# Masks of turned tiles: widened by a converting transfer on GpSimd's queue, with six places, instead of by ACT with two and five

## The chip, the cores and the metric

One Trainium2 chip, one core. The metric is the device time of one execution in microseconds (us). The median of 3 runs of the kernel before is 657.21 us (657.04 to 657.77). The engines are called PE (matrix products), DVE (vector), ACT (scalar, activations), POOL or GpSimd, and SP, which only issues transfers here. The core has 16 DMA engines, which all queues share.

## The reference

Two graph layers over 4096 nodes with 128 features and a 0/1 adjacency matrix of 4096 x 4096.

```python
h = relu(layernorm(x));  H = h @ W.T + b
e = leaky_relu(adj * (H @ a_s) + adj * (H @ a_r).T, 0.2)
x = x + softmax(where(adj > 0, e, -9e15), axis=1) @ H            # layer 0

h = relu(layernorm(x));  deg = clip(adj.sum(1), 1);  dis = deg ** -0.5
diffusion = (dis[:, None] * adj * dis[None, :]) @ h - h
sim = h @ h.T / (norm[:, None] * norm[None, :])                  # symmetric
attn = softmax(beta * sim * adj, axis=1)
x = x + diffusion + sigmoid(alpha) * (attn @ h - h)              # layer 1
```

The change touches only the last part, the masked softmax of `sim` and its product with h. Where `adj` is 0 the exponential is that of 0, so the kernel computes (exp(beta*sim) - 1) * adj against h, and adds the sum of all rows of h once.

## The kernel before

**Tiles.** The adjacency matrix, turned, is kept in SBUF as bytes (`adj8`): 128 tiles, each 128 sources by 1024 targets. Chunk c (0 to 3) is one block of 1024 targets and t (0 to 31) one block of 128 sources; tile n = 32c + t. The phases before the one in question load and convert the tiles, compute layer 0, count degrees and do the diffusion. The last phase starts at about 345 us. It makes 128 steps, one for each tile, in the order of a list (`STEPS`) written at the head of the program.

**Three kinds of step.** `sim` is symmetric, so a block of 1024 x 1024 of its exponentials off the diagonal is made once and turned for the other side.
- P, plain (32 steps): PE makes the tile of `sim` (`cosine`, L972), ACT the exponential (`expo`, L746), DVE takes 1 off and multiplies by the mask (L1382), ACT writes the high half as f16 (`y_high`, L752), DVE the low half (L1389).
- S, made and stored (48 steps): the same exponential, but it is split before the mask (ACT `u_high` L762, DVE `u_low` L1395), stored to DRAM by GpSimd (`store_u`, L538, 512 KB), and DVE multiplies both halves by a mask in f16 (L1407). Those masks come from DRAM, where they were widened in advance, into three places (`load_mask`, L533).
- X, turned (48 steps): no product and no exponential. SP brings the stored block back as a turned tile (`dma_start_transpose`, L433, 512 KB) into four, later eight places. DVE multiplies it by the mask (`mask_x`, L1416), which must be in f16 as well: it is the tile of `adj8`, widened from one byte to two. In the kernel before ACT does that (`widen_edges`, L771).

Every step ends on PE with 24 products of 128 columns (`weigh`, L985 to L988), which add to sums in PSUM. The masked tile `yp` has two places, so DVE and ACT wait for PE (`y_used`) and PE for them (`y_whole`).

**Order.** Chunk 0 has S and P steps, in chunk 1 about every fourth step is an X step, in chunk 2 every second, in chunk 3 three of four (eight P steps, 24 X steps, and the last three steps are X). PE works three `cosine` steps ahead of `weigh`. On ACT the widenings stand behind the exponential and the splitting of the step before the X steps they serve. The place of a widened mask is one of two in chunks 1 and 2, one of five in chunk 3; ACT waits until the X step that used it before is multiplied (`y_whole`). At the change from one chunk to the next ACT copies the eight sums out of PSUM (`keep_sums`, L781), behind those widenings, and PE may begin the new chunk's sums only after it (`sums_kept`).

**Queues.** GpSimd's queue (q0) carries the stores and mask loads, in the order in which GpSimd issues them; SP's (q1) the transposes and the outputs. A transpose is issued when the tile that had its place is multiplied, eight X steps before (L428 and the lines around it).

Of the kernel before, what the change touches and what calls it, by code (L numbers as in the profile page):

```python
# [23 lines left out]
F16 = mybir.dt.float16  # L24
# [28 lines left out]
def gat_then_cosine_diffusion(nc, x, adjT, WT, params, out):  # L53
# [26 lines left out]
    with ExitStack() as ctx:  # L80
# [47 lines left out]
        def flat(ap):  # L128
            return ap.rearrange("p a b -> p (a b)")
# [108 lines left out]
        X_BUFFER = [o % FEW if o < MANY else o % X_BUFFERS for o in range(len(X_STEPS))]  # L238
        XM_BUFFER = [st.o % (2 if st.c < C - 1 else 5) for st in X_STEPS]
        X_USE = [X_BUFFER[:o + 1].count(b) for o, b in enumerate(X_BUFFER)]  # L240

        def as_half(n, width):
            return flat(adj8[:, n:n + width, :]).bitcast(F16)
# [25 lines left out]
        def xmask(o):  # L269
            k = XM_BUFFER[o]  # L270
            return flat(degs[:, :, :]).bitcast(F16) if k == 0 else as_half((T - 2, R + 16, R + 18, R + 20)[k - 1], 2)

# [82 lines left out]
        umask_loaded = [sem(f"umask_loaded{k}") for k in range(MASKS)]  # L355
        xmask_ready = sem("xmask_ready")
        x_turned = [sem(f"x_turned{k}") for k in range(X_BUFFERS)]
# [85 lines left out]
        def _(pool):  # L443
# [99 lines left out]
            for k, st in enumerate(S_STEPS[R::4]):  # L543
                wait(pool, masks_widened, 16 * k)
                pool.dma_start(masks16[st.o - R:st.o - R + 4], at[st.c, st.t:st.t + 4]).then_inc(masks_widened, 16)
                if k == 3:
                    for hf in range(2):
# [3 lines left out]
                                   at[st.c, st.t:st.t + R].rearrange("t p i -> p t i")).then_inc(masks_loaded, 16)  # L551
            for st in S_STEPS:
                store_u(st)
# [7 lines left out]
        def _(act):  # L561
# [202 lines left out]

            def widen_edges(st):

                if before(XM_BUFFER, st.o) is not None:
                    act.wait_ge(y_whole, X_STEPS[before(XM_BUFFER, st.o)].s + 1)
                elif XM_BUFFER[st.o] >= 2:
                    act.wait_ge(y_whole, S_STEPS[-1].s + 1)  # L770
                nc.scalar.activation(xmask(st.o), adj8[:, st.n, :], ACT.Copy).then_inc(xmask_ready, 1)  # L771

            def keep_sums(c):
# [10 lines left out]
            for st in STEPS:  # L784
# [5 lines left out]
                if st.kind == "S":  # L790
                    u_high(st)
                for follower in takewhile(lambda a: a.kind == "X", STEPS[st.s + 1:]):
                    widen_edges(follower)
                if st.z >= 1 and st.c >= 1 and Z_STEPS[st.z - 1].s == st.c * T:
# [232 lines left out]
        def _(dve):  # L1027
# [383 lines left out]
            def mask_x(st):  # L1411

                wait(dve, y_used, st.s - 1)
                dve.wait_ge(x_turned[X_BUFFER[st.o]], 16 * X_USE[st.o])
                dve.wait_ge(xmask_ready, st.o + 1)
                nc.vector.tensor_tensor(yp[:, st.s % 2, :, :], xbuf(st.o),  # L1416
# [102 lines left out]
```

## Time and profile before

| | |
|---|---|
| median of 3 runs | 657.21 us (657.04 to 657.77) |
| profiled execution | 656.69 us, span 654.9 us, mean granted clock 0.985 |
| PE busy | 615.8 us, 94% of the span |
| DVE busy | 526.9 us, 80% |
| ACT busy | 331.0 us, 51% |
| GpSimd busy | 249.9 us, 38% |
| q0 (GpSimd's transfers) | 65.02 MB, 57.1% of the 16 engines' span |
| q1 (SP's transfers) | 31.80 MB, 27.4% |

The span runs from the first to the last instruction on the core; the time of the execution has 1.8 us more around it. "Busy" adds up the time in which an engine works; "idle before" in a row is how long it stood still ahead of an instruction, and the name behind the arrow is what released it. PEclk is PE's granted clock as a share of full speed. The DMA share is the mean over 16 engines of the time of their packets; packets overlap, so it can pass 1. MB are those written.

### The profile page before, as it was taken

Reading aid. Unit: us, or ns where it says so; the run is one execution under the profiler, and the core shown is the slowest. Engines: PE = TensorE matmul, PEld = TensorE weight load, DVE = VectorE, ACT = ScalarE, POOL = GpSimd, SP = SyncE. Lnnn points to the kernel's source line nnn. Section 1 sums busy time; section 2 is a strip of 40 time slices with the busy share of each in tenths; the row PEclk is TensorE's granted clock in tenths of the full one; section 3 lists DMA queues with packets and bytes.
Section 4 is the critical chain, followed back from the end, with each engine's and each line's share of the span. In section 5 each row is a group of like instructions: output and inputs, shape, how many; then the busy total and the mean of one; then the engine's idle time right before and its main releaser. Section 6 shows DMA issues by size and latency. Waiting matters only on the chain. (4 is left out here: it accounts for less than half of the span.)

```text
span 654.9 us, 18566 instructions
## 1 busy us (share of the span) xinstructions
PE 615.8 (94%) x8009; PEld 531.9 (81%) x8009; DVE 526.9 (80%) x717; ACT 331.0 (51%) x550; POOL 249.9 (38%) x266
## 2 busy tenths in 40 slices
PE   7999999999999995999997999998999899988984
PEld 6799899999999983888884776776777678768884
DVE  6889999999999948342426988888998799877986
ACT  3560213242541352021106788888876986775760
POOL 4889978598695140000002204554430131000000
PEclk9999999999999997999998999999999999998999
DMA  6974999999993015889987677999993599997992
GB/s 153 106 70 33 106 108 106 105 87 99 97 88 35 2 17 95 147 125 168 147 132 174 189 129 219 295 292 234 329 309 63 105 319 224 199 218 142 206 229 72
DMA packets 151095, 97.83 MB, mean 149 GB/s; under 512 B 111344, under 2 KB 136048, under 8 KB 151024
## 3 DMA queue, kind: packets, MB, share of 16 engines
q0 software_dynamic: 33840, 65.02, 57.1%
q1 hardware_dynamic: 117184, 31.80, 27.4%
q8 instruction: 53, 0.87, 0.5%
q14 instruction: 18, 0.15, 0.1%
HBM read 105.19 MB, written 37.75 MB: 218 GB/s over the span
## 5 line engine op out<-in xcount | busy, mean ns | idle before, releaser
L985 PE MATMUL ps<-cbuf,stage 128*128 128x129 f16 x1008 | 179.6, 221 | 13.7 <-DVE stage L1389 6.1
L987 PE MATMUL ps<-cbuf,stage 128*128 128x128 f16 x1008 | 179.4, 223 | 0.0
L988 PE MATMUL ps<-cbuf,stage 128*128 128x129 f16 x1008 | 179.1, 220 | 0.0
L985 PEld LDWEIGHTS ps<-cbuf,stage 128*128 128x128 f16 x1008 | 97.7, 97 | 32.4 <-DVE stage L1389 13.3
L944 PE MATMUL ps<-stage,adj 128*128 128x256 f16 x1024 | 114.7, 276 | 8.2 <-DVE res L1294 8.1
L883 PE MATMUL ps<-gbuf,wt 128*128 (+1 forms) x688 | 121.0, 219 | 0.8 <-DVE wt L1199 0.8
L886 PE MATMUL ps<-gbuf,wt 128*128 (+1 forms) x688 | 121.1, 223 | 0.0
L888 PE MATMUL ps<-gbuf,wt 128*128 (+1 forms) x688 | 120.9, 218 | 0.0
L972 PE MATMUL ps<-gbuf 128*128 128x512 f16 x480 | 117.9, 382 | 2.1 <-DVE res L1294 1.1
L944 PEld LDWEIGHTS ps<-stage,adj 128*128 128x128 fp8e5 x1024 | 101.3, 99 | 21.3 <-DVE res L1294 8.4
L1199 DVE SCALAR_TENSOR_TENSOR wt<-ps,disd,adj 128x1024 f32<-128x1024 f32 x86 | 109.1, 1281 | 5.3 <-ACT ps L631 0.7
L987 PEld LDWEIGHTS ps<-cbuf,stage 128*128 128x128 f16 x1008 | 98.6, 98 | 5.9 <-issue 0.3
L988 PEld LDWEIGHTS ps<-cbuf,stage 128*128 128x128 f16 x1008 | 100.5, 100 | 0.0
L538 POOL DMA_DIRECT2D scratch<-adj x48 | 43.1, 897 | 125.7 <-DVE adj L1395 125.7
L746 ACT ACTIVATE wt<-ps,sc 128x1024 f32<-128x1024 f32 x54 | 64.7, 1198 | 34.7 <-DVE sc L1467 23.6
L972 PEld LDWEIGHTS ps<-gbuf 128*128 128x128 f16 x480 | 43.8, 98 | 41.7 <-ACT wt L746 1.7
L496 POOL TENSOR_TENSOR degs<-degs,adj 128x512 int32<-128x512 int32 x56 | 73.1, 1305 | 1.7
L888 PEld LDWEIGHTS ps<-gbuf,wt 128*128 128x128 f16 x688 | 68.5, 100 | 0.0
L883 PEld LDWEIGHTS ps<-gbuf,wt 128*128 128x128 f16 x688 | 66.6, 97 | 0.9 <-issue 0.9
L886 PEld LDWEIGHTS ps<-gbuf,wt 128*128 128x128 f16 x688 | 67.0, 97 | 0.0
L883 PE MATMUL ps<-gbuf,stage 128*128 (+1 forms) x336 | 60.1, 219 | 1.1 <-DVE stage L1199 1.1
L886 PE MATMUL ps<-gbuf,stage 128*128 (+1 forms) x336 | 60.1, 223 | 0.0
(169 smaller groups left out, 1108.6 us busy)
## 6 DMA issues: line engine op xcount, KB each, us to landing
scratch<-adj POOLq DMA_DIRECT2D x48, 512.0 KB, 5.1
adj<-adjT POOLq DMA_DIRECT2D x64, 256.0 KB, 9.1
masks<-adjT POOLq DMA_DIRECT2D x10, 1024.0 KB, 8.9
adj<-masks POOLq DMA_DIRECT2D x40, 256.0 KB, 4.9
res<-x SPq DMA_DIRECT2D x4, 512.0 KB, 6.7
adj<-adjT POOLq DMA_DIRECT2D x1, 2048.0 KB, 14.1
out<-res SPq DMA_DIRECT2D x3, 512.0 KB, 5.2
adj<-scratch SPq DMA_TRANSPOSE x48, 5.6
```

The lines of the kernel that those rows point to most:

```text
L496: nc.gpsimd.tensor_tensor(degw, before, adj_words[:, 2 * m:2 * m + 2, :], ALU.add).then_inc(count_step, 1)
L538: pool.dma_start(scratch[st.c, :, st.t * P:(st.t + 1) * P, :].rearrange("r p i -> p r i"), ubuf(st.o).rearrange("p r k i -> p r (k i)")).t ...
L746: nc.scalar.activation(qbuf(z), area(z % 2), ACT.Exp, bias=col(C_NB), scale=col(C_BSC)).then_inc(q_ready, 1)
L883: pe.matmul(acc(fb, r, A), high[:, w], G[:, 0:A], start=t == 0 and isinstance(k0, int) and r % BK == 0, stop=False, skip_group_check=True)
L886: pe.matmul(acc(fb, r, A), high[:, w], G[:, A:2 * A], start=False, stop=False, skip_group_check=True)
L888: mm = pe.matmul(acc(fb, r, A), low[:, w], G[:, 0:A], start=False, stop=False, skip_group_check=True)
L944: mm = pe.matmul(ps[:, D_BANKS[hf][r // 2], (r % 2) * 2 * D:(r % 2 + 1) * 2 * D], edges[:, r * P:(r + 1) * P], dh[:, t, :, :].rearrange("p ...
L972: mm = pe.matmul(ps[:, 2 * (z % 2) + f, :], hnT[:, a, st.t * P:(st.t + 1) * P], hnT[:, b, st.c * CW + f * 512:st.c * CW + (f + 1) * 512], ...
L985: pe.matmul(acc(4, r, A), hi, hp[:, st.t, 0:A], start=first and r % BK == 0, stop=False, skip_group_check=True)
L987: pe.matmul(acc(4, r, D), hi, hp[:, st.t, A:A + D], start=False, stop=False, skip_group_check=True)
L988: mm = pe.matmul(acc(4, r, A), lo, hp[:, st.t, 0:A], start=False, stop=False, skip_group_check=True)
L1199: nc.vector.scalar_tensor_tensor(out=weights(n), in0=cbp, scalar=disd[:, t:t + 1], in1=adj8[:, n, :], op0=ALU.max, op1=ALU.mult).then_inc( ...
```

## The change

ACT no longer widens the masks of X tiles. GpSimd issues a transfer from SBUF to SBUF instead, which reads the byte tile of `adj8` (128 x 1024 bytes) and writes it as f16 (256 KB). There are six places for the result in all chunks: the first two as before, the other four where tiles 88 to 95 of `adj8` lay, which nothing reads any more at that time. Each place has a semaphore of its own. The first six transfers are issued behind the eighth store and its mask load; at every X step from the second on, the transfer for the X step five further on is issued, behind a wait until the X step before the current one is multiplied.

```diff
-        XM_BUFFER = [st.o % (2 if st.c < C - 1 else 5) for st in X_STEPS]
+        XMASKS = 6
+        XM_BUFFER = [st.o % XMASKS for st in X_STEPS]
...
-            return flat(degs[:, :, :]).bitcast(F16) if k == 0 else as_half((T - 2, R + 16, R + 18, R + 20)[k - 1], 2)
+            if k == 0:
+                return flat(degs[:, :, :]).bitcast(F16)
+            return as_half(T - 2 if k == 1 else 2 * T + 3 * R + 2 * (k - 2), 2)
...
-            for st in S_STEPS:
+            def widen_edges(st):
+
+                if st.o >= XMASKS:
+                    pool.wait_ge(y_whole, X_STEPS[st.o - XMASKS].s + 1)
+                pool.dma_start(xmask(st.o), adj8[:, st.n, :]).then_inc(xmask_ready[XM_BUFFER[st.o]], 16)
+
+            for st in STEPS:
+                if st.s == R:
+                    for follower in X_STEPS[0:XMASKS]:
+                        widen_edges(follower)
+                if st.kind == "X" and st.o + XMASKS - 1 < len(X_STEPS) and st.o >= 1:
+                    widen_edges(X_STEPS[st.o + XMASKS - 1])
+                if st.kind != "S":
+                    continue
                 store_u(st)
...
-            def widen_edges(st):
-
-                if before(XM_BUFFER, st.o) is not None:
-                    act.wait_ge(y_whole, X_STEPS[before(XM_BUFFER, st.o)].s + 1)
-                elif XM_BUFFER[st.o] >= 2:
-                    act.wait_ge(y_whole, S_STEPS[-1].s + 1)
-                nc.scalar.activation(xmask(st.o), adj8[:, st.n, :], ACT.Copy).then_inc(xmask_ready, 1)
...
-                for follower in takewhile(lambda a: a.kind == "X", STEPS[st.s + 1:]):
-                    widen_edges(follower)
...
-                dve.wait_ge(xmask_ready, st.o + 1)
+                dve.wait_ge(xmask_ready[XM_BUFFER[st.o]], 16 * (st.o // XMASKS + 1))
```

On ACT, at the change from chunk 2 to chunk 3, this stood before (L746 the exponential, L752 the high half, L771 a widening, L781 a copy of sums):

```order
L771 ACTIVATE adj<-adj 128x1024 [waits y_whole]
L771 ACTIVATE degs<-adj 128x1024 [waits y_whole]
L771 ACTIVATE adj<-adj 128x1024 [waits y_whole]
L746 ACTIVATE wt<-ps,sc 128x1024 [waits y_whole,z_ready]
L752 ACTIVATE stage<-wt 128x1024 [waits y_used,y_ready]
L771 ACTIVATE adj<-adj 128x1024 [waits y_whole] x3
L781 ACTIVATE stage<-ps 128x387 [waits sums_ready,out_ready]
L781 ACTIVATE stage<-ps 128x387 [waits sums_ready]
```

And this stands there now (L761 the exponential, L767 the high half, L788 a copy of sums):

```order
L761 ACTIVATE wt<-ps,sc 128x1024 [waits y_whole,z_ready]
L767 ACTIVATE stage<-wt 128x1024 [waits y_used,y_ready]
L788 ACTIVATE stage<-ps 128x387 [waits sums_ready,out_ready]
L788 ACTIVATE stage<-ps 128x387 [waits sums_ready]
L788 ACTIVATE stage<-ps 128x258 [waits y_used]
```

The six widenings around the exponential are gone, and the copies of sums follow the high half directly.

On GpSimd, at the last stores, in the first half of chunk 2, this stood before (L538 a store, L533 a mask load):

```order
L533 DMA adj<-masks 128x1024 [waits y_whole]
L538 DMA scratch<-adj 128x8x256 [waits ulo_ready]
L533 DMA adj<-masks 128x1024 [waits y_whole]
L538 DMA scratch<-adj 128x8x256 [waits ulo_ready] x2
L80 UNCONDITIONAL_BRANCH
```

And now (L540 a store, L535 a mask load, L558 a widening transfer):

```order
L535 DMA adj<-masks 128x1024 [waits y_whole]
L558 DMA degs<-adj 128x1024 [waits y_whole]
L540 DMA scratch<-adj 128x8x256 [waits ulo_ready]
L558 DMA adj<-adj 128x1024 [waits y_whole]
L540 DMA scratch<-adj 128x8x256 [waits ulo_ready]
L558 DMA adj<-adj 128x1024 [waits y_whole] x4
L558 DMA degs<-adj 128x1024 [waits y_whole]
L558 DMA adj<-adj 128x1024 [waits y_whole] x5
L558 DMA degs<-adj 128x1024 [waits y_whole]
```

Between two stores there now stands a widening with a wait of its own, and behind the last store there are further widenings, where GpSimd had nothing left to do.

## Rows read from the trace of the kernel before

**Rows 1.** The page, busy us (share of the span) and instructions of each engine.
```profile
PE 615.8 (94%) x8009; PEld 531.9 (81%) x8009; DVE 526.9 (80%) x717; ACT 331.0 (51%) x550; POOL 249.9 (38%) x266
```

**Rows 2.** Groups by line, ACT, 436 to 655 us: busy, mean ns, idle before.
```profile
L771 ACT ACTIVATE adj<-adj 128x1024 f16<-128x1024 uint8 x31 | 32.1, 1046 | 7.5 <-DVE stage L1416 7.5
L771 ACT ACTIVATE degs<-adj 128x1024 f16<-128x1024 uint8 x17 | 17.8, 1045 | 4.0 <-DVE stage L1416 4.0
```

**Rows 3.** Waits, 400 to 655 us: us in total, times, longest.
```profile
ACT stage L752 <- PE ps L988: 29.2, 18, 4.2
```

**Rows 4.** Windows: length; PE, PEld, DVE, ACT, POOL busy; PEclk, DMA share, GB/s.
```profile
436.00:450.00 14.00, 12.35 (x138) 8.75 (x137) 10.76 (x10) 12.77 (x14) 7.15 (x10) 1.00 0.85 255
508.00:520.00 12.00, 10.32 (x127) 7.70 (x125) 9.06 (x8) 11.56 (x14) 1.46 (x2) 1.00 0.41 89
580.00:592.00 12.00, 7.92 (x95) 5.97 (x93) 6.58 (x6) 10.57 (x13) 0.00 (x0) 0.94 0.96 198
590.80:594.20 3.40, 3.25 (x33) 3.27 (x34) 0.46 (x1) 1.77 (x4) 0.00 (x0) 0.54 0.76 159
```

**Rows 5.** Timeline of ACT, change to chunk 3: start, us, what, idle before.
```profile
583.60 1.06 ACT L771 ACTIVATE adj<-adj 128x1024 f16<-128x1024 uint8 x1 [0.60 <-DVE stage L1416]
586.60 1.99 ACT L771 ACTIVATE adj<-adj 128x1024 f16<-128x1024 uint8 x2
589.37 1.06 ACT L771 ACTIVATE adj<-adj 128x1024 f16<-128x1024 uint8 x1 [0.78 <-DVE stage L1416]
590.34 0.86 ACT L781 ACTIVATE stage<-ps 128x387 f32<-128x387 f32 x2
```

**Rows 6.** Timeline of PE, the same change.
```profile
585.81 0.39 PE L972 MATMUL ps<-gbuf 128*128 128x512 f16 x1 [0.40 <-ACT wt L746]
...
590.96 0.27 PE L985 MATMUL ps<-cbuf,stage 128*128 128x129 f16 x1 [3.68 <-ACT stage L781]
```

**Rows 7.** Windows, two more.
```profile
556.00:568.00 12.00, 12.00 (x160) 9.50 (x158) 10.37 (x10) 8.99 (x10) 0.00 (x0) 1.00 1.21 207
592.00:604.00 12.00, 11.70 (x166) 10.44 (x165) 9.82 (x11) 5.67 (x6) 0.00 (x0) 0.92 0.72 134
```

**Rows 8.** DMA queues in 60:200, then 522:545 (two), then 562:585: packets, MB, share.
```profile
q0 software_dynamic: 14137, 13.63, 108.6%
...
q1 hardware_dynamic: 10911, 2.75, 68.7%
q0 software_dynamic: 1123, 3.94, 43.5%
...
q1 hardware_dynamic: 19629, 4.94, 117.2%
```

**Rows 9.** Transposes of SP: issue and landing, around 548, then 631 us.
```profile
544.61 3.41 SPq L433 DMA_TRANSPOSE adj<-scratch  x1
DMA to landing us min/median/max: 9.4/10.2/10.9
...
631.73 2.19 SPq L433 DMA_TRANSPOSE adj<-scratch  x1
DMA to landing us min/median/max: 4.3/5.3/6.4
```

**Rows 10.** Timeline of DVE, two X products.
```profile
557.75 1.22 DVE L1416 TENSOR_TENSOR stage<-adj 128x2048 f16<-128x2048 f16 x1
...
644.77 1.23 DVE L1416 TENSOR_TENSOR stage<-adj 128x2048 f16<-128x2048 f16 x1 [0.16 <-PE ps L988]
```

**Rows 11.** Timeline of GpSimd, ninth store and the mask load behind it.
```profile
395.67 0.91 POOL L538 DMA_DIRECT2D scratch<-adj  x1 [23.75 <-DVE adj L1395]
396.57 0.57 POOL L533 DMA_DIRECT2D adj<-masks  x1
```

**Rows 12.** The page, DMA issues: KB each, median us to landing.
```profile
adj<-masks POOLq DMA_DIRECT2D x40, 256.0 KB, 4.9
adj<-scratch SPq DMA_TRANSPOSE x48, 5.6
```

More of the change, by code:

```diff
@@ L15 @@
 from contextlib import ExitStack
-from itertools import takewhile
 import concourse.bass as bass
@@ L355, in gat_then_cosine_diffusion @@
         umask_loaded = [sem(f"umask_loaded{k}") for k in range(MASKS)]
-        xmask_ready = sem("xmask_ready")
+        xmask_ready = [sem(f"xmask_ready{k}") for k in range(XMASKS)]
         x_turned = [sem(f"x_turned{k}") for k in range(X_BUFFERS)]
```

## The prediction, made before the changed kernel was run

> **What bounds the kernel now.** The page comes first: PE is busy for 615.8 of 654.9 us and ACT for 331.0 [rows 1], so work taken from ACT pays only where PE stands still for ACT. The grouped lines give what is taken away: two groups of widenings on L771, 31 and 17, at 1.05 us each, 49.9 us of ACT's time [rows 2]. The waits after 400 us say what ACT itself waits for: above all for PE, 29.2 us ahead of L752 [rows 3]. So ACT is mostly ahead of PE, and most of the 49.9 us stands in gaps that stay.
>
> The windows of PE show the exceptions. PE stands still for 1.65 us in 436 to 450, 1.68 us in 508 to 520 and 4.08 us in 580 to 592 [rows 4]. These are the three changes of chunk. The last is read off ACT's timeline: the widening at 583.60 waits for a place and holds the exponential for step 100 behind it, two widenings run from 586.60, one more waits for its place until 589.37, and only after it do the sums of chunk 2 leave PSUM (L781, 590.34) [rows 5]. PE had waited 0.40 us for the exponential and 3.68 us for the sums [rows 6]. Its granted clock is then 0.54 from 590.8 to 594.2 [rows 4], close to the 1.2 GHz level, after it had stood still.
>
> Then the view that the change moves load to, the DMA engines. Their share is 1.21 in 556 to 568, and only 0.96 and 0.72 in the two windows from 580 to 604 [rows 4, 7]. The share sums the times of packets that overlap, so it passes 1; about 1.2 is what it shows here when the engines never rest. Nearly all of it is the transposed tiles: 117.2% between 562 and 585, with nothing from GpSimd [rows 8]. PE is the bound, but the DMA engines are the next one, close behind, from 518 us on.
>
> **The DMA prices.** A transposed tile is 0.524 MB. Between 562 and 585 the queue moved 4.94 MB, 9.4 tiles in 23 us, 2.44 us each [rows 8]. Beside stores and mask loads, 522 to 545, the transposes moved 2.75 MB (5.24 tiles, 12.8 us by that price), which leaves 10.2 us for 3.94 MB of GpSimd's queue [rows 8]: 386 GB/s, so 0.68 us for 262 KB. The two costs add up; the engines had no spare room there.
>
> **What is added.** 48 transfers that read 128 KB and write 256 KB of SBUF. No row shows a widening transfer, so it is bounded. Upper end: the casting loads at 60 to 200 us are 52 pairs of tiles, 13.63 MB in 140 us [rows 8], 2.69 us per 256 rows of 1024 elements; if an engine needs so long per row whatever its bytes, 128 rows cost 1.35 us. Those loads read four bytes for each one written, 389 GB/s on the wider side, which is the same rate as 386 above; so the wider side's bytes explain both rows, and by them 262 KB cost 0.68 us. Lower end: only the 131 KB read count, or the new packets slip in beside the transposes, 0.34 us. I take 0.68, the value on which two rows agree.
>
> The Trainium skill (DMA: Bandwidth & Descriptors, "Issuing engines are not separate DMA queues") says that DMAs started by different engines run on the same 16 DMA engines and interleave; the trace agrees, since transposes that land in 4.3 us alone needed up to 10.9 us beside GpSimd's stores. The same page ("Anatomy of one DMA") puts the variable part at bytes over 436 GB/s, 0.60 us here; with that the sum below would be 3.7 us instead of 6.6.
>
> **The sum.** The engines run without rest from 518 us, about X step 63, where the transposes of chunk 2 begin. The widenings issued from there on are those of X tiles 12 to 47, since GpSimd asks for the sixth place ahead: 36 x 0.68 = 24.5 us of engine time. The twelve before it fall where DMA has rest: six are asked for ahead of chunk 1, in a pause of GpSimd's queue, six in chunk 1, where only one step in four or so is an X step.
> Against the 24.5 us stands the room that is left. First the idle share: (1 - 0.96/1.2) x 12 = 2.4 us and (1 - 0.72/1.2) x 12 = 4.8 us, together 7.2 us [rows 4, 7]. Second the cushion at the end: the last transpose is issued at 631.73 and lands 4.3 us later [rows 9], 636.0, and its tile is read at 644.77 [rows 10]: 8.7 us. 24.5 - 7.2 - 8.7 = 8.6 us by which the last tile is late.
>
> Before that stretch ACT gives something back: the widening inside the change to chunk 1 and the two inside the change to chunk 2 go, and with them part of the 1.65 and 1.68 us that PE stood still. I take 0.8 + 1.2 = 2.0 us, about 60% of the two, since the copies of sums and the exponentials there stay. The change to chunk 3 would give 3.68 + 0.40 us of waiting (4.1) and about 1.6 us of clock (3.4 us at 0.54 would be 1.8 at full). It lies inside the stretch that DMA now sets: whoever reads tiles sooner only waits sooner for the next. I count it at nothing, and at 5.7 us where DMA stays hidden.
> Sum: 8.6 - 2.0 = +6.6 us. Against the profiled execution's 656.7 us that is 663.3; the median of the runs before is 0.5 us above that execution, so the forecast for the median is 663.8 us.
>
> Where it should first be late: chunk 2. Eight transposes are issued between 518 and 555, in a stretch that already has one store, one mask load and one transpose for every two steps; 8 x 0.68 = 5.4 us are added, and the thinnest cushion there is 2.2 us (of the two transposes issued around 548 the one of 544.61 is that of 10.9 us, so it landed at 555.5, and is read at 557.75) [rows 9, 10]. So some 3 us of the loss fall there, and the rest from the middle of chunk 3 on, where from 590.96 to 644.77 us [rows 6, 10] 24 X tiles are read, one in 2.24 us, and each asks for 2.44 + 0.68 = 3.12 us.
>
> **What costs nothing.** GpSimd's issue: it has only stores and mask loads after 400 us, 0.91 and 0.57 us [rows 11]; another 48 x 0.57 = 27 us fit its pauses. The first six widenings stand behind the eighth store and ahead of the ninth, where it waits 23.75 us for DVE [rows 11]. The later ones wait on the mask product of the X step before, which has run before the S step whose store is queued behind them, so no store is held; in chunk 3 nothing is queued behind but the next widening. If such a wait did hold a store, ACT's next splitting would wait for the buffer's store. The masks themselves come five X steps ahead, some 11 us in chunk 3, against 4.9 us for a mask to land [rows 12]; they are not what is late. DVE's instructions and PE's are the same.
>
> **The rivals.**
> B, hidden: a widening costs 0.34 us or less. 36 x 0.34 = 12.2 us is under the room of 15.9 us, and chunk 2 is late by at most 8 x 0.34 - 2.2 = 0.5 us. Then all of ACT's relief counts: 2.0 + 5.7 - 0.5 = 7.2 us, 650.0 us. For it speaks that short pieces of the trace mix both queues at well over 289 GB/s; against it, that the price of 2.44 + 0.68 us holds over all 23 us of 522 to 545. It decides from 0.44 us a widening down (36 x 0.44 = 15.9).
> C, dear rows: a row's conversion costs what a 4 KB row costs, 1.35 us. 48.6 - 15.9 - 2.0 = +30.7 us, 687.9 us. For it: every converting transfer in the trace moved 1024 elements a row in the same time, whether to one or two bytes. Against it: plain stores go at that rate as well.
> D, the change doesn't pay and doesn't cost: DMA is late by just what ACT gives back in chunk 3 as well, or PE's waits in the changes of chunk turn out to hang on the exponentials. 656 to 658.5 us.
> **How the numbers follow.** A, the forecast (0.5 to 1.0 us a widening), 0.44, its own range 658.5 to 674. C 0.21, B 0.25, D 0.10, half of it within 0.2%. About 0.2% (1.3 us) is what a measurement of this kernel can tell from no change. So faster 0.25, same 0.05, slower 0.70. The range takes B's end nearly whole and most of C: 651 to 684.
> **What would show it.** Right: L771 gone, ACT near 281 us; 48 transfers more in GpSimd's queue, and its share of the 16 engines up by some 5% of the span (48 x 0.68 = 33 us); DVE waiting ahead of the X product for transposed tiles in the second half of chunk 3, and PE behind it; landing times of the transposes up, from 5.6 us in the middle [rows 12] to over 7; no stop of 3.7 us at the change to chunk 3. Wrong: no such wait and the share near 1.2 as before (B), or a widening's packets at twice the expected time (C). If the wait is for masks and not for tiles, the step on five places ahead is wrong.

## The result, and the profile after

The changed kernel took 695.54 us (median of four executions, 689.27 to 697.88) against 657.12 us (656.49 to 657.77): a ratio of 1.057, 95% interval 1.0499 to 1.064, 38.4 us slower. The forecast was 663.8 us and its range ended at 684. The sign was forecast, the size not. Ratios and their intervals, here and below, leave out executions more than 1.5% above the fastest of the same kernel.

The profiled execution took 694.89 us, its span 693.0 us against 654.9 before. First the page: busy us (share) and instructions of each engine, the two DMA queues (packets, MB, share of 16 engines), two lines of costly groups, and the DMA issues with KB each and median us to landing.

```profile
PE 626.4 (90%) x8009; PEld 537.7 (78%) x8009; DVE 527.7 (76%) x717; ACT 285.2 (41%) x502; POOL 275.5 (40%) x314
...
q0 software_dynamic: 40752, 77.61, 61.9%
q1 hardware_dynamic: 117184, 31.80, 30.1%
...
L1412 DVE TENSOR_TENSOR stage<-adj 128x2048 f16<-128x2048 f16 x48 | 58.5, 1219 | 19.6 <-DMA adj<-masks 19.3
...
adj<-masks POOLq DMA_DIRECT2D x40, 256.0 KB, 6.0
adj<-adj POOLq DMA_DIRECT2D x40, 256.0 KB, 5.1
```

The change is carried out as described: ACT is busy 45.8 us less than in [rows 1] (331.0 to 285.2, near the 281 forecast). But the product of an S step (L1412) now waits 19.3 us for masks that GpSimd's queue loads. The 38.1 us of longer span have two parts: PE's idle time grew from 39.1 to 66.6 us (span less busy), 27.5 us, and its busy time from 615.8 to 626.4, 10.6 us, with the same 8009 matmuls at a lower granted clock (0.960 in the mean against 0.985). Of the signs named beforehand, q0's share of the engines rose from 57.1% to 61.9% of a longer span, which is 374 to 429 us of packet time, 55 us more where 33 were expected; the transposes' median landing is 6.6 us and not over 7, and it is their longest landings that tell.

Windows of the changed kernel show where, with the columns of [rows 4]: length; PE, PEld, DVE, ACT, POOL busy; PEclk, DMA share, GB/s.

```profile
466.00:516.00 50.00, 35.04 (x330) 25.40 (x328) 27.70 (x29) 19.01 (x17) 11.84 (x17) 0.80 1.15 196
...
472.00:484.00 12.00, 7.89 (x62) 5.54 (x63) 7.60 (x9) 4.58 (x4) 4.02 (x6) 0.72 1.14 271
484.00:496.00 12.00, 7.62 (x82) 6.10 (x81) 5.72 (x8) 4.71 (x4) 2.39 (x4) 0.81 1.18 154
...
562.00:580.00 18.00, 5.43 (x54) 4.47 (x53) 4.80 (x6) 1.20 (x1) 2.25 (x3) 0.63 1.24 169
...
604.00:616.00 12.00, 12.00 (x160) 9.50 (x158) 10.37 (x9) 6.46 (x6) 1.59 (x3) 1.00 1.36 241
616.00:628.00 12.00, 12.00 (x176) 10.21 (x174) 10.26 (x10) 5.64 (x8) 2.45 (x5) 1.00 1.17 218
...
652.00:664.00 12.00, 9.46 (x120) 8.16 (x119) 7.81 (x7) 2.15 (x2) 1.59 (x3) 0.86 1.34 267
664.00:676.00 12.00, 8.65 (x140) 7.83 (x138) 7.27 (x7) 1.06 (x1) 1.59 (x3) 1.00 1.32 240
```

And the kernel before, in the stretch of its chunk 1 that stood in no row yet:

```profile
472.00:484.00 12.00, 12.00 (x145) 9.19 (x144) 11.42 (x13) 10.21 (x9) 6.03 (x9) 1.00 1.10 301
484.00:496.00 12.00, 12.00 (x145) 9.21 (x144) 11.17 (x10) 7.70 (x8) 1.88 (x3) 1.00 0.82 233
```

PE loses 15.0 us in 466 to 516 (50.00 less 35.04), 12.6 in 562 to 580, and 5.9 in 652 to 676. The first is chunk 1, where nothing was expected; the second is the first half of chunk 2, where its last stores run and 3 us were expected (the change to chunk 3 comes only at 621.7 us); only the third is the loss forecast for the tail. Not all of the third is new: at the same distance from its end, from 613.9 to 637.9 us, the kernel before stands still for 2.3 us (busy 21.68 of 24), so 3.6 us of the 5.9 are added. The DMA columns are what to read here. In 484 to 496 the share is 1.18, so the engines look as full as ever, and yet they move 154 GB/s, where 301 went through at a share of 1.10 before. The share counts the time that packets take, not what they move: here each packet takes longer. I call this a crawl below.

How it reaches PE is read off the transposes (SP's line: duration ns, first and last start, then us from issue to landing). These are those issued at 449.4, 458.9, 468.6, 484.1 and 518.7 us.

```profile
L435 SPq DMA_TRANSPOSE adj<-scratch x1: 5941/5941/5941, 449.4 to 449.4; - x1
DMA to landing us min/median/max: 11.3/11.3/11.3
...
L435 SPq DMA_TRANSPOSE adj<-scratch x1: 1697/1697/1697, 458.9 to 458.9; - x1
DMA to landing us min/median/max: 15.7/15.7/15.7
...
L435 SPq DMA_TRANSPOSE adj<-scratch x1: 13034/13034/13034, 468.6 to 468.6; - x1
DMA to landing us min/median/max: 27.9/27.9/27.9
...
L435 SPq DMA_TRANSPOSE adj<-scratch x1: 15002/15002/15002, 484.1 to 484.1; - x1
DMA to landing us min/median/max: 27.7/27.7/27.7
...
L435 SPq DMA_TRANSPOSE adj<-scratch x1: 1301/1301/1301, 518.7 to 518.7; - x1
DMA to landing us min/median/max: 5.0/5.0/5.0
```

From X step to X step the landing grows from 11.3 to 27.9 us, where the longest of the kernel before was 10.9 [rows 9], the one issued at 500.8, not among these lines, needed 16.1, and once chunk 1's transfers are through the landing is 5.0 again. The mask loads suffer too. This is one on GpSimd's timeline (start, us, idle before), and behind it its landing:

```profile
492.74 0.55 POOL L535 DMA_DIRECT2D adj<-masks  x1 [5.77 <-DVE stage L1412]
```

```profile
DMA to landing us min/median/max: 17.0/17.0/17.0
```

And these are products on DVE's timeline that had to wait:

```profile
509.85 1.23 DVE L1412 TENSOR_TENSOR stage<-adj 128x2048 f16<-128x2048 f16 x1 [7.90 <-DMA adj<-masks]
...
575.73 1.23 DVE L1421 TENSOR_TENSOR stage<-adj 128x2048 f16<-128x2048 f16 x1 [13.01 <-issue]
```

492.74 + 17.0 is 509.7, when the product at 509.85 starts. A load cannot be issued before the previous product has freed its place (5.77 us of waiting), so one late landing delays the next issue. The X product at 575.73 is booked on "issue", but a transpose issued at 549.6 needed 26.0 us and landed at 575.6: it waits for a turned tile.

What the queues carry in the second crawl, 564 to 580, and around the change to chunk 3, 604 to 634 (packets, MB, share of 16 engines):

```profile
q1 hardware_dynamic: 2410, 0.61, 86.1%
q0 software_dynamic: 632, 1.84, 38.5%
...
q1 hardware_dynamic: 20227, 5.10, 100.0%
q0 software_dynamic: 1258, 2.31, 26.0%
```

A transposed packet takes 0.861 x 16 us x 16 / 2410 = 0.091 us in the crawl. In [rows 8], 562 to 585 before, it was 1.172 x 23 x 16 / 19629 = 0.022 us: four times as much. From 604 to 634, where only widenings stand beside the transposes, it is 1.000 x 30 x 16 / 20227 = 0.024 us, and nothing crawls. There 2.31 MB are 8.8 widenings of 262 KB, and 26.0% of 30 us are 7.8 us: 0.88 us each. That counts overlapping packet time, of which full engines show about 1.2 us in each us. By the prediction's own way of pricing, 5.10 MB are 9.73 turned tiles of 2.44 us, 23.7 us, and the 6.3 us left of 30 are 0.71 us for each of the 8.8 widenings.

### The profile page after: what moved, and what is told of

Same layout as the page of the kernel before. It is cut to its first block and busy times, and to the rows that moved or that the text cites. A ratio compares the mean times of both kernels' runs of the same rounds, so it can differ in the third digit from the quotient of the medians.

```text
span 693.0 us, 18566 instructions
## 1 busy us (share of the span) xinstructions
PE 626.4 (90%) x8009; PEld 537.7 (78%) x8009; DVE 527.7 (76%) x717; ACT 285.2 (41%) x502; POOL 275.5 (40%) x314
## 3 DMA queue, kind: packets, MB, share of 16 engines
q0 software_dynamic: 40752, 77.61, 61.9%
## 5 line engine op out<-in xcount | busy, mean ns | idle before, releaser
L990 PE MATMUL ps<-cbuf,stage 128*128 128x129 f16 x1008 | 184.7, 224 | 41.3 <-DVE stage L1421 20.0
L992 PE MATMUL ps<-cbuf,stage 128*128 128x128 f16 x1008 | 184.5, 226 | 0.0
L993 PE MATMUL ps<-cbuf,stage 128*128 128x129 f16 x1008 | 184.2, 223 | 0.0
L990 PEld LDWEIGHTS ps<-cbuf,stage 128*128 128x128 f16 x1008 | 99.4, 99 | 62.6 <-DVE stage L1412 23.9
L977 PE MATMUL ps<-gbuf 128*128 128x512 f16 x480 | 121.7, 391 | 1.7 <-DVE res L1299 1.1
L992 PEld LDWEIGHTS ps<-cbuf,stage 128*128 128x128 f16 x1008 | 100.4, 100 | 6.2 <-issue 0.8
L993 PEld LDWEIGHTS ps<-cbuf,stage 128*128 128x128 f16 x1008 | 102.3, 101 | 0.0
L761 ACT ACTIVATE wt<-ps,sc 128x1024 f32<-128x1024 f32 x54 | 64.8, 1200 | 56.4 <-PE ps L977 32.5
L540 POOL DMA_DIRECT2D scratch<-adj x48 | 43.6, 908 | 93.2 <-DVE adj L1400 92.7
L1412 DVE TENSOR_TENSOR stage<-adj 128x2048 f16<-128x2048 f16 x48 | 58.5, 1219 | 19.6 <-DMA adj<-masks 19.3
L1421 DVE TENSOR_TENSOR stage<-adj 128x2048 f16<-128x2048 f16 x40 | 48.9, 1223 | 31.1 <-issue 15.6
L888 PEld LDWEIGHTS ps<-gbuf,wt 128*128 128x128 f16 x688 | 66.6, 97 | 1.0 <-issue 1.0
```

The source lines that it names most:

```text
L761: nc.scalar.activation(qbuf(z), area(z % 2), ACT.Exp, bias=col(C_NB), scale=col(C_BSC)).then_inc(q_ready, 1)
L888: pe.matmul(acc(fb, r, A), high[:, w], G[:, 0:A], start=t == 0 and isinstance(k0, int) and r % BK == 0, stop=False, skip_group_check=True)
L977: mm = pe.matmul(ps[:, 2 * (z % 2) + f, :], hnT[:, a, st.t * P:(st.t + 1) * P], hnT[:, b, st.c * CW + f * 512:st.c * CW + (f + 1) * 512], ...
L990: pe.matmul(acc(4, r, A), hi, hp[:, st.t, 0:A], start=first and r % BK == 0, stop=False, skip_group_check=True)
L992: pe.matmul(acc(4, r, D), hi, hp[:, st.t, A:A + D], start=False, stop=False, skip_group_check=True)
L993: mm = pe.matmul(acc(4, r, A), lo, hp[:, st.t, 0:A], start=False, stop=False, skip_group_check=True)
```

## The experiments

Each ratio is to the kernel before on the same chip, whose medians were 656.52 to 656.80 us. Where no number of executions is given, there were two, and one of them has the trace.

### The price of the transfer alone, and of its conversion

Two kernels keep ACT's widenings and add 48 transfers into places that nobody reads, at the changed kernel's points of issue. The first converts, the second copies f16 to f16.

```diff
+ pool.dma_start(as_half(2*T + 3*R + 2*(st.o % 4), 2), adj8[:, st.n, :]).then_inc(spare_filled[st.o % 4], 16)
```

> The kernel before, ACT's widening and its places untouched, and beside it GpSimd issues at the points of the changed kernel the same 48 converting transfers (bytes to f16, 256 KB, SBUF to SBUF) into four spare places that nobody reads. Theory L (the load on the DMA engines and the mixing of its packets with stores and transposes is the whole loss): as slow as the changed kernel or a little slower, 690 to 705 us, since ACT's relief is not there; transposes land late in chunk 1 already. Rival P (the loss comes from X and S steps waiting for the masks' new places and semaphores): 657 to 662 us.

> As d_cast, but each spare transfer is a plain copy of 256 KB of f16 inside SBUF, with no conversion (same bytes written, twice the bytes read). Theory L in its plain form (bytes on the wider side count): equal to d_cast within 5 us. Rival V (the conversion itself blocks the engines): 657 to 668 us, at least 20 us below d_cast.

Measured: 674.85 us with conversion (ratio 1.0254, 1.0176 to 1.0333) and 676.36 us without (1.0277, 1.0173 to 1.0381), from two executions each. The conversion is not the cause; an ordinary copy that writes as many bytes costs the same 18 to 20 us. But this is half of the 38, and it is lost elsewhere. The windows of the converting one (the kernel with spare conversions), and behind them SP's line of all 48 transposes:

```profile
472.00:484.00 12.00, 12.00 (x147) 9.16 (x145) 11.24 (x13) 10.30 (x10) 6.90 (x10) 1.00 1.13 299
484.00:496.00 12.00, 12.00 (x147) 9.17 (x145) 11.36 (x11) 6.80 (x7) 2.27 (x4) 1.00 1.07 286
...
532.00:544.00 12.00, 9.70 (x126) 7.43 (x125) 8.36 (x11) 7.19 (x7) 4.33 (x7) 1.00 1.09 258
544.00:556.00 12.00, 0.63 (x11) 0.45 (x8) 0.87 (x1) 0.00 (x0) 0.00 (x0) 0.64 1.26 190
```

```profile
L434 SPq DMA_TRANSPOSE adj<-scratch x48: 1300/2958/18602, 374.1 to 658.0; - x48
DMA to landing us min/median/max: 4.3/6.5/27.9
```

Chunk 1 runs without a stop; chunk 2 has one of 13.7 us in 24 (2.30 + 11.37), at 190 GB/s. The landing reaches 27.9 us again, while its median stays near that of [rows 12].

### Which chunks the loss comes from

The changed kernel with ACT widening some of the X tiles again: the queue widens chunk 3 only, or chunks 1 and 2 only.

```diff
- pool.dma_start(xmask(st.o), adj8[:, st.n, :]).then_inc(xmask_ready[XM_BUFFER[st.o]], 16)
+ if st.c == C - 1:      # the other kernel: if st.c < C - 1
+     pool.dma_start(xmask(st.o), adj8[:, st.n, :]).then_inc(xmask_ready[XM_BUFFER[st.o]], 16)
```

> The changed kernel with its six places, but ACT widens the masks of the 24 X tiles of chunks 1 and 2 and GpSimd's queue only those of the 24 of chunk 3 (no stores run there). Theory M (the loss is made where stores, mask loads, transposes and widenings mix in GpSimd's queue, chunks 1 and 2): 655 to 666 us, with at most 10 us lost in chunk 3 by bytes. Rival N (the loss is simply proportional to widenings): about 676 us, half of the 38 us.

> The other half: GpSimd's queue widens the masks of the 24 X tiles of chunks 1 and 2, ACT those of chunk 3. Theory M: 680 to 695 us, nearly the whole loss. Rival N: about 676 us.

Measured: chunk 3 alone 655.17 us (eight executions, 653.95 to 658.2; ratio 0.9977, 0.9953 to 1.0), chunks 1 and 2 alone 687.72 us (1.045, 1.0371 to 1.0529). The transfers of chunks 1 and 2 by themselves cost 31 us, where the prediction had placed 3. The two halves (+31.0 and -1.5) do not add up to the +38.4 of the whole: 9 us come only with both. Chunk 3's widenings pay for themselves by about as much as they cost. The longest landing is 9.9 us, and part of what the change of chunk gives is lost in the tail:

```profile
616.00:628.00 12.00, 8.55 (x141) 7.90 (x138) 7.26 (x7) 3.15 (x3) 2.28 (x5) 1.00 1.33 257
628.00:640.00 12.00, 9.63 (x134) 9.09 (x135) 9.12 (x8) 1.11 (x2) 0.53 (x1) 0.86 1.23 245
```

PE stands still for 5.8 us of these 24; at the same distance from its end (618.4 to 642.4 us) the kernel before does so for 3.5.

### Is it the transposes?

The changed kernel with plain loads of the same bytes in place of the transposes, so that the X tiles are not turned.

```diff
- sp.dma_start_transpose(xbuf(o), scratch[ct, st.t % R, rows, :]).then_inc(x_turned[X_BUFFER[o]], 16)
+ sp.dma_start(as_half(X_PLACES[X_BUFFER[o]], 4).rearrange("p (r i) -> p r i", i=2*P),
+              scratch[ct, st.t % R, rows, :].rearrange("(p r) i -> p r i", p=P)).then_inc(x_turned[X_BUFFER[o]], 16)
```

> The changed kernel, but SP brings the stored blocks back by plain loads of the same 512 KB (4 KB rows, not turned), so the X tiles hold the wrong order of elements. Theory X (the loss comes from transposes, whose small packets take their turn with GpSimd's packets and crawl while GpSimd's queue is full): the long stops go, 645 to 655 us. Rival L (plain load on the 16 engines): a plain load of 524 KB costs about 1.4 us instead of 2.44, so the demand stays close to what the engines give in chunk 1 and first half of chunk 2, and a loss of 10 us or more over the kernel before remains, 665 us or more.

Measured: 651.88 us (ratio 0.9925, 0.9905 to 0.9945). Same bytes, same queues, all 48 widenings by the queue, and the long stops are gone, in its windows too:

```profile
484.00:496.00 12.00, 12.00 (x147) 9.17 (x145) 11.71 (x11) 6.68 (x6) 2.22 (x4) 1.00 0.75 238
...
532.00:544.00 12.00, 10.88 (x156) 9.19 (x156) 10.60 (x14) 5.87 (x5) 4.53 (x7) 1.00 1.07 407
544.00:556.00 12.00, 11.12 (x143) 8.48 (x141) 10.96 (x14) 3.36 (x3) 2.06 (x4) 1.00 1.02 371
```

At a share of 1.02 to 1.07 the engines move 371 to 407 GB/s. Only together with transposes do they fall to 150 to 200 at the same or a higher share. Chunk 1 alone would not show this, as a plain load is also the cheaper transfer (0.524 MB at 386 GB/s, an estimate of 1.4 us against 2.44) and the share there is only 0.75 to 1.00. In chunk 2 the engines are full, PE loses 2.0 us from 532 to 556, and the rate holds all the same.

### Is it GpSimd's queue?

Three kernels. One is the kernel before with 48 spare plain copies of 256 KB on SP's own queue, each behind a transpose. One is the kernel before with 48 spare loads of 256 KB from DRAM on GpSimd's queue. One is the changed kernel whose stores of chunks 1 and 2 carry 64 KB instead of 512, while the transposes read what chunk 0 stored.

```diff
+ sp.dma_start(as_half(2*T + 3*R + 2*(o % 4), 2), flat(gbuf)[:, 0:CW]).then_inc(spare_filled[o % 4], 16)
...
+ pool.dma_start(as_half(2*T + 3*R + 2*(st.o % 4), 2), masks16[st.o % 32]).then_inc(spare_filled[st.o % 4], 16)
...
- pool.dma_start(scratch[st.c, :, ...], ubuf(st.o)...)
+ n = R if st.c == 0 else 1
+ pool.dma_start(scratch[st.c, 0:n, ...], ubuf(st.o)[:, 0:n]...)
```

> The kernel before with 48 spare plain copies of 256 KB inside SBUF, which nobody reads, on SP's own queue, one behind each transpose. Same bytes as d_copy, other queue. Theory X: the copies no longer lengthen GpSimd's queue, transposes keep their pace as long as engines have room: under 667 us, at least 8 us below d_copy (676.4). Rival L: the bytes alone count, so 674 to 680 us like d_copy.

> The kernel before with 48 spare loads of 256 KB from DRAM (f16 masks, as the mask loads) on GpSimd's queue at the points of the changed kernel, read by nobody. Theory B (any 256 KB in GpSimd's queue does it): 670 to 680 us, as d_cast and d_copy. Rival S (it is the transfer from SBUF to SBUF that collides with the transposes' writes): under 665 us.

> The changed kernel, all 48 widening transfers and all transposes as they are, but the stores of chunks 1 and 2 carry one row of blocks in eight (64 KB instead of 512 KB), and every transpose reads what chunk 0 stored, so X tiles of chunks 2 and 3 hold other data. Theory B (the crawl needs a backlog in GpSimd's queue, which the stores make; the widening is only what tips it over): no stops in chunks 1 and first half of 2, 648 to 658 us. Rival W (any widening beside a transpose makes it crawl): stops remain, over 675 us.

Measured: 671.41 us for SP's queue (1.0223, 1.0193 to 1.0253), 677.38 for loads from DRAM (1.0313, 1.0273 to 1.0354), 653.05 with small stores (eight executions, 650.82 to 657.47; 0.9948, 0.991 to 0.9985). The first fell between the two expectations and met neither: 15 us for the same bytes on SP's queue, with a longest landing of 16.8 us against 29.1 for the same copies on GpSimd's queue, so the load hurts on either queue and rather more on GpSimd's (by 5 us, between pairs of executions on two chips, and at other points of issue). The second says that it makes little difference whether the added bytes come from SBUF or DRAM. The third shows the changed kernel without a stop in chunk 1 or 2; its windows, and behind them the landing of its transposes:

```profile
472.00:484.00 12.00, 12.00 (x146) 9.20 (x144) 11.24 (x14) 8.91 (x8) 5.21 (x10) 1.00 0.75 185
...
544.00:556.00 12.00, 12.00 (x161) 9.62 (x159) 11.22 (x13) 4.33 (x5) 1.40 (x3) 1.00 1.30 259
```

```profile
DMA to landing us min/median/max: 4.4/6.6/12.0
```

In the kernels so far the crawl comes where transposes meet full stores and something more beside them, on the same queue or on SP's. 544 to 556 here shows that a share of 1.30 by itself is harmless, at 259 GB/s. What it is about the stores stays open. Cut to an eighth, three of them need 3 x 1.36 x 7/8 = 3.6 us less of the engines in each X period (the share from 472 to 484 is 0.75), they write less to DRAM, and GpSimd's queue is shorter; no run changes one of these alone.

### Is it two transposes in flight?

The changed kernel, with each transpose issued only when the one before has landed.

```diff
+ sp.wait_ge(x_turned[X_BUFFER[o - 1]], 16 * X_USE[o - 1])
  sp.dma_start_transpose(xbuf(o), scratch[ct, st.t % R, rows, :]).then_inc(x_turned[X_BUFFER[o]], 16)
```

> The changed kernel, but SP issues a transpose only when the one before has landed, so never two in flight. If a crawling transpose needs a second one beside it (theory D, two transposes block each other), landing times stay under 13 us and the time falls to 660 to 672 us (some of it lost to the missing overlap in chunk 3). If one transpose beside GpSimd's backlog is enough (theory B), landings above 20 us remain and the time is 690 us or more.

Measured: 733.38 us (727.77 and 739.0, the trace is of the second). Stops stand in chunks 1 and 2 all the same, with landings up to 17.6 us, as its windows and its transposes' landing show:

```profile
484.00:496.00 12.00, 7.47 (x65) 5.59 (x66) 7.25 (x7) 2.42 (x3) 3.99 (x6) 0.72 1.12 246
556.00:568.00 12.00, 5.52 (x45) 4.02 (x43) 5.22 (x6) 0.39 (x1) 1.46 (x2) 0.72 1.07 198
```

```profile
DMA to landing us min/median/max: 4.1/4.9/17.6
```

One transpose beside the loaded queue is enough. Part of the 27.9 us of the changed kernel is one transpose waiting behind the other, so the landings I had expected above 20 us did not come; and the transposes, one at a time, no longer keep up with chunk 3, whence the time.

### What ACT's relief is worth, and what it does

The kernel before with the widening left out: every X product uses the f16 in the first place, whatever it is. And the changed kernel with ACT kept as busy as before: it widens each mask once more into a spare place, behind waits for earlier X steps as in the kernel before.

```diff
- for follower in takewhile(lambda a: a.kind == "X", STEPS[st.s + 1:]):
-     widen_edges(follower)
...
- dve.wait_ge(xmask_ready, st.o + 1)
...
- xmask(st.o).unsqueeze(1).broadcast_to([P, 2, CW]), ALU.mult).then_inc(y_whole, 1)
+ xmask(0).unsqueeze(1).broadcast_to([P, 2, CW]), ALU.mult).then_inc(y_whole, 1)
```

```diff
+ for follower in takewhile(lambda a: a.kind == "X", STEPS[st.s + 1:]):
+     if follower.o >= 2:
+         lag = 2 if follower.c < C - 1 else 5
+         act.wait_ge(y_whole, X_STEPS[follower.o - lag].s + 1)
...
+     nc.scalar.activation(stage[:, 3, CW//2:CW].bitcast(F16), adj8[:, follower.n, :], ACT.Copy).then_inc(spare_done, 1)
```

> The kernel before with the widening left out altogether (the X products use whatever f16 lies in the first place), so it shows what ACT's relief is worth when nothing is paid for it. By the working of the prediction 7.7 us less than before: 649 us. Rival R (ACT's relief is worth little since the changes of chunk hang on the exponentials and sums): 654 to 657 us. If it is above 657, faster S steps in chunks 1 and 2 already overload the queues by themselves.

> The changed kernel, and ACT widens each X tile's mask all the same, behind waits as before, into a spare place that nobody reads. Theory F (the relief of ACT makes S steps of chunk 1 faster, which fills GpSimd's queue and starts the crawl there already): no stop in chunk 1, 672 to 682 us, like d_cast. Rival (ACT's pace has no part in it; the 20 us between d_cast and the changed kernel come from DVE waiting for masks and places): 690 us or more, with stops between 466 and 516 us.

Measured: 649.00 us without widening (ratio 0.9881, 0.9862 to 0.9901), 7.5 us of relief against 7.7 by the prediction's terms. The changed kernel with a busy ACT takes 673.16 us (1.0241, 1.0179 to 1.0304), 22 us less than the changed kernel itself. Giving ACT more work, with the waits that belong to it, makes it faster. Its windows:

```profile
484.00:496.00 12.00, 12.00 (x147) 9.17 (x144) 11.44 (x11) 6.72 (x7) 2.35 (x4) 1.00 1.13 281
...
544.00:556.00 12.00, 3.27 (x26) 2.88 (x27) 4.08 (x5) 2.15 (x2) 1.47 (x2) 0.63 1.20 188
```

Chunk 1 has no stop, chunk 2 keeps the one of the spare transfers. In these traces the crawl in chunk 1 appears only with both, the transfers and the relieved ACT. The parts are not additive: -7.5 for relief, +18.2 for transfers, +38.4 for the two. The relief does not raise the pace of chunk 1: its transposes are issued every 9.5 to 9.7 us in the changed kernel up to the stop, and every 9.1 to 9.6, from 449 to 488 us, in the kernel before and with a busy ACT. It moves single stores: two that are issued at 443.75 and 446.98 us with a busy ACT, 3.2 us apart, stand at 445.02 and 447.35 in the changed kernel, 2.3 apart. Whether this closer order sets off the crawl is not shown; the kernel without widening has it too, and no stop.

### Versions that keep the gain

Three splits of the same work, all with six places and with the copies of sums moved ahead of ACT's widenings. ACT widens all 48; or the queue widens X tiles 0 to 5 and 24 to 29; or it widens 0 to 5, 8, 9 and 24 to 35. The last one was measured twice, with four and with ten executions.

```diff
+ def by_queue(st):
+     return False                                                    # ACT widens all
+     return st.o < 6 or 24 <= st.o < 30                              # twelve by the queue
+     return st.o < 6 or st.o in (8, 9) or 24 <= st.o < 36            # twenty by the queue
```

> ACT widens, as before, but with the six places of the changed kernel, and at a change of chunk the copies of sums stand ahead of the widenings. No transfer is added. Theory: the stop of 3.68 us and the slow clock behind it at the change to chunk 3 go, about 4 to 5.7 us: 651.5 to 653.5 us. Rival: the widenings behind the sums come late for the three X steps and the stop only moves, 656 to 658 us.

> Six places, copies of sums ahead of the widenings on ACT; GpSimd's queue widens only X tiles 0 to 5 (asked for in its pause ahead of chunk 1) and 24 to 29 (asked for in the second half of chunk 2, where no store runs), ACT the other 36. From act_six_sums (652.4) towards no_widen (649.0): 650 to 652 us. Rival: ACT's relief in chunk 1 tips the queues over, 660 us or more in some executions.

> As hybrid_a, with X tiles 8, 9 and 30 to 35 on GpSimd's queue as well. If transfers in chunk 3 are covered by the transposes' cushion of 8.7 us, 649.5 to 651.5 us; if the two of chunk 1 cost the crawl, 660 us or more.

> hybrid_b again, more rounds: 649 to 651 us, ratio 0.989 to 0.992, with an execution now and then above 652 where one transpose crawls.

Measured: 652.42 us with all by ACT (ten executions, 651.59 to 667.21; ratio 0.9936, 0.9925 to 0.9948), 653.26 us with twelve by the queue (four executions, 651.02 to 658.5; 0.9935, 0.9911 to 0.9958), 649.74 us (four executions, 649.01 to 653.32; 0.991, 0.988 to 0.9941) and in the second series 650.09 us (ten executions, 648.69 to 671.03; 0.9905, 0.9868 to 0.9941) with twenty. Twelve by the queue missed the 650 to 652 us expected of it, the others met theirs. By its median the last is the best version found: 6.5 us, 1%, below the kernel before, and it nearly reaches the 649.0 us at which widening is free. 4 us of that come from six places and the order of ACT's instructions, without any transfer. Its windows, and the landing of its transposes:

```profile
472.00:484.00 12.00, 12.00 (x147) 9.17 (x145) 11.32 (x13) 9.36 (x9) 6.92 (x10) 1.00 1.14 302
...
544.00:556.00 12.00, 12.00 (x162) 9.83 (x161) 11.23 (x14) 6.04 (x6) 0.29 (x1) 1.00 1.15 246
580.00:592.00 12.00, 12.00 (x164) 9.71 (x162) 10.77 (x10) 6.31 (x8) 2.12 (x4) 1.00 1.20 239
```

```profile
DMA to landing us min/median/max: 4.1/6.1/11.3
```

The change to chunk 3 (580 to 592), which cost 4.08 us in [rows 4], costs nothing. The median does not tell all: of the ten executions 655.56, 662.67, 668.71 and 671.03 us stand apart from the other six at 648.69 to 650.37, and two of those of act-only widening are at 661.61 and 667.21. The kernel before has such stragglers as well (660.38, 660.44, 662.07 and 662.83 us, four in 50), but fewer. The mean of the ten is 655.5 us for twenty by the queue and 654.7 for all by ACT, against 656.8 and 656.5 for the kernel before beside them, so of the 6.5 us 1.3 are left in the mean, less than the 1.8 of the kernel in which ACT widens all.

One straggler has a trace. The profiled execution of the kernel with twelve by the queue is the slowest of its four, 658.5 us, and it shows a crawl in chunk 2, with a longest landing of 18.1 us:

```profile
544.00:556.00 12.00, 9.33 (x116) 7.01 (x114) 8.70 (x11) 4.30 (x4) 0.90 (x1) 1.00 1.15 136
556.00:568.00 12.00, 8.95 (x102) 6.83 (x101) 6.47 (x6) 3.98 (x4) 0.00 (x0) 0.86 1.17 189
```

PE loses 5.7 us here, and none from 544 to 568 in the kernel before. Yet no widening transfer is issued between 380 and 570.9 us: only stores, mask loads and transposes are under way, those of the kernel before. So the crawl can begin without any added transfer, if less often and for a shorter time. That the other stragglers are such crawls too is a guess.

## Why the prediction was wrong

**The step that failed** is "The twelve before it fall where DMA has rest". It was taken from the low window of 508 to 520 [rows 4] and from the fact that only one step in four is an X step. The window to look at was 472 to 484, with a share of 1.10 (shown above), and the sum to make was per X period. By the prediction's own prices three stores and three mask loads are 3 x 1.36 + 3 x 0.68 = 6.1 us, a transpose 2.44: 8.6 of the 9.6 us from one transpose to the next (449.4, 458.9, 468.6). The low window of a chunk's end had stood in for its middle. But this sum alone would not have forecast the loss: with a widening of 0.7 us it is 9.3 of 9.6 and still fits, and the kernels with spare transfers have the same sum and run through chunk 1 without a stop.

**The second step that failed** is one of the prices: "The two costs add up". Near saturation they do not. With added prices, 48 transfers cost at most 48 x 0.71 = 34 us of engine time, part of it in room; the measured crawl instead drops the rate of all engines to 169 GB/s over 18 us of chunk 2 and to 196 over 50 us of chunk 1, and then goes away. This is why the size was missed in these chunks (27.6 us in two stretches instead of 3), and it would have been missed even with chunk 1 in the sum. It is the step that counts most.

The Trainium skill (DMA: Bandwidth & Descriptors, "SWDGE vs HWDGE vs iDMA") says that inside each DMA engine the two kinds of queues are served in turn, packet by packet. If the packets of the profile are those it means, a transposed packet would wait for at most one packet of GpSimd's queue, of 2.9 KB and 0.156 us here (38.5% x 16 us x 16 / 632). As an estimate its time would rise towards 0.02 + 0.16 us, and that is the direction of the measured 0.091. But the waiting would be paid back in bytes of the other queue, as many packets of it as transposed ones; the trace shows 632 against 2410, and a sum of 154 GB/s. Read so, the rule fits the longer packets and not the lost rate.

**C, the dear rows,** comes nearest in time (687.9 us) and is wrong in mechanism: where nothing crawls a widening costs 0.71 us in the prediction's measure, close to the 0.68 of the forecast and far from 1.35, and a plain copy in its place costs the same total. This term held. That C's time lies only 7.6 us from the measured one is chance. B and D fall with the time; what B described, a widening that is hidden, comes near only with plain loads (651.9 us), with small stores (653.1) or with twenty chosen tiles (649.7 and 650.1 us).

**"They are not what is late"**, said of the masks, holds for the widened ones: no wait on them stands in the profile by name. What the step did not consider are the masks of the S steps, which the same queue loads: 19.3 us of DVE's waits. The statement that GpSimd's issue costs nothing held: issues take 0.55 and 0.91 us as in [rows 11], and the landing, not the issue, is late.

**ACT's relief** was sized right where DMA is not in the way: 7.5 us measured, 2.0 + 5.7 forecast. Of the three changes of chunk the last one is as the prediction said; in the changed kernel, too, PE does not stop there (12.00 of 12 us busy from 616 to 628). What the prediction had not seen is that relief has a price in chunk 1. By the busy-ACT run the relief, with the added transfers beside it, brings on the stop there, about 22 us, though the kernel that widens nothing at all has the same relief, and no stop (longest landing 11.2 us).

**The tail** was right in kind and too large: DVE waits for turned tiles as forecast, 10.0 us in seven waits from 648 to 683 us, and PE loses 5.9 us from 652 to 676 at a share of 1.32 to 1.34, of which 3.6 are added, against 8.6 forecast.

**What stays open** is why a transposed packet takes 0.09 us instead of 0.02 while the rate of all engines falls. Shown are some conditions: transposes (plain loads of the same bytes end it), full stores beside them (small stores end it, whether by their load, their writes or the length of the queue), with little difference what the added bytes are (converting, copying, from DRAM: 674.9, 676.4, 677.4 us), and one transpose in flight, which is enough. How near the kernel before stands to that edge is not measured; a graded load would tell. The straggler with twelve by the queue, which crawls with no added transfer under way, says that it is near.

## What to carry to other kernels

Before moving work to a DMA queue beside DMA transposes, add up the bytes per period for each stage and each queue, not for the average of a chunk, and leave some room. At 8.6 of 9.6 us one more transfer of 256 KB stopped chunk 1 in the changed kernel and not in those with a busy ACT, so a sum that still fits is no promise here, and the price can be tens of microseconds. A DMA share above 1 says little; read GB/s beside it, and the longest landing rather than the median (27.9 against 10.9, while the medians were 6.6 and 5.6). Look at every execution and not only at the median, since such a stop can come in some of them only. Where an engine is relieved ahead of a resource near its limit, test the relief alone and the added load alone, since here they gave -7.5 and +18.2 but +38.4 together.

## What the runs showed of the hardware

A kernel with 48 transfers that widen uint8 to f16 inside SBUF took as long as one with 48 plain f16 copies that write the same bytes (674.9 against 676.4 us). The Trainium skill (DMA: Bandwidth & Descriptors, "Latency and other measured facts") gives 261 GB/s for a transpose with a non-contiguous middle dimension and some 350 to 400 for a contiguous one. The blocks read here are contiguous in DRAM, and in [rows 8] they go at 215 GB/s alone (4.94 MB in 23 us), below both; in the crawl all queues together reach 154. The same bytes loaded plainly go through at 371 to 407 GB/s with the same stores beside them. And the changed kernel with more work for ACT was 22 us faster than the one with less.
